# Residual and bias of the attention layer accumulated in PSUM by TensorE

## The edit

In the attention pass the buffers `r_s` move to PSUM (two tiles in place of `p_m`). TensorE accumulates, for each of the four tiles, the three heads' products, the identity times the residual tile, and a row of ones times the bias row. The stage `rows` of VectorE is gone; the norm's statistics (VectorE) and its scaling (ScalarE) read the PSUM tile. `multiply` now waits for the residual's load and for the norm of the block two before. The residual is loaded with a lag of one step in place of two.

```diff
@@ -1856,7 +1856,7 @@
                 self.x_s = [sb(f"{n}_x{s}", [P, G * D]) for s in (two if self.a else range(3))]
                 self.x_r = [sb(f"{n}_x_r{s}", [P, G * D]) for s in two] if self.a else self.x_s
                 self.x_beta = [sb(f"{n}_x_beta{s}", [P, G * D]) for s in range(4)]
-                self.r_s = [sb(f"{n}_r{s}", [P, G * D]) for s in two]
+                self.r_s = [ps(f"{n}_p_r{s}", [P, G * D]) if self.a else sb(f"{n}_r{s}", [P, G * D]) for s in two]
                 self.y_s = [sb(f"{n}_y{s}", [P, G * D]) for s in range(3)]
                 self.o_s = [sb(f"{n}_o{s}", [P, G * D]) for s in two]
                 self.g_s = [sb(f"{n}_g{s}", [P, G * H1]) for s in two]
@@ -1865,7 +1865,7 @@
                 self.p_o = ps(f"{n}_p_o", [P, G * P])
                 self.p_g = ps(f"{n}_p_g", [P, G * H1])
                 m = self.m
-                self.link, self.link_c = Steps(m.link, 2 if self.a else 1), Steps(m.link_c, 2)
+                self.link, self.link_c = Steps(m.link, 1), Steps(m.link_c, 2)
                 self.link_f, self.link_g = Steps(m.factor_step, 1), Steps(m.factor_step_b, 1)
 
             def base(self):
@@ -1890,8 +1890,7 @@
                     nc.sync.wait_ge(self.m.stored_b[s], blocks_in(self.r.blocks, s) * DMA)
 
             def stats_1(self, b):
-                if not self.a:
-                    self.link.at(b)
+                self.link.at(b)
                 nc.vector.wait_ge(self.m.rows_ready, b.n + 1)
                 self.n1.variance(self.link, self.r_s[b.s], b, self.m.varied)
 
@@ -2274,7 +2273,7 @@
                 u_t = [sb(f"u_t{h}", [D, SLOTS]) for h in range(3)]
                 firsts, joined = sb("firsts", [P, HD]), sb("joined", [P, HD])
                 p_t = [ps(f"p_t{i}", [P, SLOTS]) for i in range(3)]
-                p_m, p_c = ps("p_m", [P, SLOTS]), ps("p_c", [P, HD])
+                p_c, ones_row = ps("p_c", [P, HD]), sb("ones_row", [1, P])
 
                 def head(tile, c, h):
                     return tile[:, c * HD + h * D:c * HD + (h + 1) * D]
@@ -2334,7 +2333,7 @@
                             sp.wait_ge(summed, b.n + 1)
                             sp.dma_start(rows_a.rows(raw, b), split(acc[b.s4], P, CH, HD)).then_inc(raw_stored[b.s4], DMA)
 
-                        pipeline(sp, [(load, 0, NBA), (store_sums, 1, NBE), (load_again, 2, NBA), (n.store, 7, NBA),
+                        pipeline(sp, [(load, 0, NBA), (store_sums, 1, NBE), (load_again, 1, NBA), (n.store, 7, NBA),
                                       (n.store_next, 9, NBA)])
                         n.stores_done()
 
@@ -2373,18 +2372,8 @@
                             nc.vector.tensor_tensor(split(u[b.s], P, CH, HD), sums, split(own_w[b.s], P, CH, HD), ALU.add
                                                     ).then_inc(m.combined, 1)
 
-                        def rows(b):
-                            n.link.at(b)
-                            dve.wait_ge(m.multiplied, b.n + 1)
-                            if b.after(2):
-                                dve.wait_ge(m.normed, b.n - 1)
-                            v = split(n.r_s[b.s], P, CH)
-                            nc.vector.tensor_tensor(v, split(p_m, P, CH), row_of(gat_row, P, CH), ALU.add).then_inc(m.link, 1)
-                            dve.wait_ge(m.link, n.link.count())
-                            dve.wait_ge(m.loaded_b[b.s], (b.pair + 1) * DMA)
-                            nc.vector.tensor_tensor(v, v, split(n.x_r[b.s], P, CH), ALU.add).then_inc(m.rows_ready, 1)
-
-                        pipeline(dve, [(rows, 3, NBA), (n.stats_1, 3, NBA), (add_own, 1, NBA), (n.factors_2, 6, NBA), (n.gain, 5, NBA),
+                        nc.vector.memset(ones_row[:, :], 1.0).then_inc(prepared, 1)
+                        pipeline(dve, [(n.stats_1, 3, NBA), (add_own, 1, NBA), (n.factors_2, 6, NBA), (n.gain, 5, NBA),
                                        (n.add_x, 5, NBA), (n.stats_2, 5, NBA), (n.factors_1, 3, NBA), (n.out_rows, 8, NBA)])
 
                     @block.tensor
@@ -2406,14 +2395,19 @@
 
                         def multiply(b):
                             pe.wait_ge(m.evacuated, b.n + 1)
-                            if b.after(1):
-                                pe.wait_ge(m.rows_ready, b.n)
+                            pe.wait_ge(m.loaded_b[b.s], (b.pair + 1) * DMA)
+                            if b.after(2):
+                                pe.wait_ge(m.normed, b.n - 1)
                             for c in range(CH):
+                                r_c = n.r_s[b.s][:, c * D:(c + 1) * D]
                                 for h in range(3):
-                                    last = nc.tensor.matmul(p_m[:, c * D:(c + 1) * D], u_t[h][:, c * P:(c + 1) * P],
-                                                            head_w[:, h * D:(h + 1) * D], start=(h == 0), stop=(h == 2))
-                            last.then_inc(m.multiplied, 1)
-
+                                    nc.tensor.matmul(r_c, u_t[h][:, c * P:(c + 1) * P], head_w[:, h * D:(h + 1) * D],
+                                                     start=(h == 0), stop=False)
+                                nc.tensor.matmul(r_c, ident[:, :], n.x_r[b.s][:, c * D:(c + 1) * D], start=False, stop=False)
+                                last = nc.tensor.matmul(r_c, ones_row[:, :], gat_row[0:1, :], start=False, stop=True)
+                            last.then_inc(m.rows_ready, 1)
+
+                        pe.wait_ge(prepared, 1)
                         pipeline(pe, [(n.next_weight, 8, NBA), (n.turn_out, 7, NBA), (multiply, 2, NBA), (sum_tails, 1, NBA),
                                       (turn, 1, NBA)])
 
@@ -2435,7 +2429,7 @@
                         def evacuate(b):
                             act.wait_ge(m.turned, b.n + 1)
                             if b.after(1):
-                                act.wait_ge(m.multiplied, b.n)
+                                act.wait_ge(m.rows_ready, b.n)
                             for h in range(3):
                                 last = nc.scalar.copy(u_t[h][:, :], p_t[h][:, :])
                             last.then_inc(m.evacuated, 1)
```

## The computation

```python
xp = (x @ W).reshape(n, H, OUT)                      # H = 3, OUT = 128
# attn: softmax over the edges (and the loop) that end in a node
agg = segment_sum(attn[:, :, None] * xp[row2], col2, n)
y = (agg.reshape(n, H * OUT) + gat_bias) @ lin_W + lin_b
h = x + y
mu, var = h.mean(-1), ((h - mu) ** 2).mean(-1)
x_gat = (h - mu) * rsqrt(var + eps) * ln_g + ln_b
x = layernorm(x + x_gat)
```

## The kernel as it stood

| | |
|---|---|
| time, median of 3 runs | 11439.74 us (11438.87 to 11455.76) |
| profiled execution: time, span | 11440.46 us, 11438.5 us |
| busy in the whole span: TensorE, VectorE, ScalarE, GpSimd | 56%, 76%, 52%, 62% |
| attention pass | about 5900 to 7290 us of the span |
| busy in 6200 to 6900 us: TensorE, VectorE, ScalarE, GpSimd | 418.57, 675.24, 446.74, 490.17 us of 700 |
| granted TensorE clock in 6200 to 6900 us | 0.72 |

### One profiled run, no edit

How to read it: one execution, slowest core, us unless ns; L and a number is a source line. 1 busy time by engine, 2 the same in 40 slices (tenths; PEclk the granted TensorE clock), 3 DMA queues, 4 the chain that set the end, 5 groups by cost and what they waited for, 6 DMA issues and landing times. The chain is left out here.

```text
span 11438.5 us, 142984 instructions
## 1 busy us (share of the span) xinstructions
PE 6460.2 (56%) x32428; PEld 5355.3 (47%) x32428; DVE 8668.0 (76%) x34467; ACT 5958.9 (52%) x14065; POOL 7133.8 (62%) x6603
## 2 busy tenths in 40 slices
PE   6127666667774656677746555686400556677700
PEld 3016655556564555667735555574300234445500
DVE  8449899976667999899989999765544556799910
ACT  0016565657776999889846666422200112477710
POOL 5726533337776788676636667577777777533367
PEclk9569976678886555578867777655555556799955
DMA  3889866652223777634424444453322234566632
GB/s 95 268 290 314 281 235 237 234 167 74 75 75 117 222 219 219 185 130 143 141 83 139 138 138 138 128 146 95 73 48 45 67 81 132 153 202 199 199 99 81
DMA packets 1048017, 1746.43 MB, mean 153 GB/s; under 512 B 308046, under 2 KB 538249, under 8 KB 1047107
## 3 DMA queue, kind: packets, MB, share of 16 engines
q1 hardware_dynamic: 811264, 1412.97, 37.2%
q0 software_dynamic: 175936, 218.82, 9.2%
q10 hardware_dynamic: 59970, 105.49, 2.7%
HBM read 1013.98 MB, written 733.73 MB: 153 GB/s over the span
## 5 line engine op out<-in xcount | busy, mean ns | idle before, releaser
L1256 POOL DMA_INDIRECT g_got<-scaled,row_src x2352 | 2219.0, 943 | 1327.2 <-issue 697.6
L884 DVE SCALAR_TENSOR_TENSOR g_sums<-g_got,first,g_sums 128x128 f32<-128x128 f32 (+3 forms) x3136 | 878.1, 280 | 1024.5 <-DMA g_got<-scaled,row_src 1014.2
L596 PE MATMUL g_b_p_z<-sb_L_gnn_W,g_b_u_t 128*128 128x128 f32 (+2 forms) x4890 | 1102.7, 392 | 42.7 <-DVE g_b_z L1050 42.7
L1163 ACT COPY g_b_u_t<-g_b_p_t 128x1024 f32<-128x1024 f32 (+3 forms) x490 | 358.4, 731 | 1463.0 <-PE g_b_p_t L587 1308.4
L596 PEld LDWEIGHTS g_b_p_z<-sb_L_gnn_W,g_b_u_t 128*128 128x128 f32 x4890 | 936.6, 276 | 117.0 <-issue 90.8
L596 PE MATMUL g_a_p_z<-sb_L_gnn_W,g_a_u_t 128*128 128x128 f32 (+3 forms) x2574 | 660.3, 403 | 476.0 <-DVE g_sums L1053 167.0
L888 DVE SCALAR_TENSOR_TENSOR g_sums<-g_sums,cont,g_got 128x128 f32<-128x128 f32 (+3 forms) x3128 | 883.4, 282 | 0.0
L1256 POOL DMA_INDIRECT g_got<-wide,row_src x392 | 369.7, 943 | 715.4 <-DVE g_a_own L1018 587.6
L596 PEld LDWEIGHTS g_a_p_z<-sb_L_gnn_W,g_a_u_t 128*128 128x128 f32 (+1 forms) x2574 | 495.2, 272 | 644.0 <-ACT g_a_u_t L1163 486.5
L587 PE MATMUL g_b_p_t<-ident,g_b_own 128*128 128x128 f32 (+1 forms) x2445 | 490.4, 336 | 515.8 <-DMA g_b_own<-in_x 475.7
L2292 POOL DMA_INDIRECT gb_got<-x,row_src x392 | 540.3, 1378 | 240.4 <-POOLq L184 136.1
(11 more groups left out here) (479 smaller groups left out, 23106.0 us busy)
## 6 DMA issues: line engine op xcount, KB each, us to landing
raw<-gb_acc SPq DMA_DIRECT2D x98, 768.0 KB, 3.9
xs<-f_o ACTq DMA_DIRECT2D x97, 516.0 KB, 3.8
f_x<-in_x ACTq DMA_DIRECT2D x97, 512.0 KB
g_b_own<-in_x SPq DMA_DIRECT2D x97, 512.0 KB
wide<-g_b_o SPq DMA_DIRECT2D x97, 512.0 KB, 4.2
g_b_own<-wide SPq DMA_DIRECT2D x97, 512.0 KB
g_b_res<-in_x SPq DMA_DIRECT2D x97, 512.0 KB, 5.5
x<-g_b_o SPq DMA_DIRECT2D x97, 512.0 KB, 2.7
```

Of the source, the lines that this page charges most:

```text
L596: last = nc.tensor.matmul(dst_psum[0:p, q * g * width:(q * g + n) * width], turned_tile[0:n * k, q * P:q * P + p], weight[0:n * k, 0:n * w ...
L884: nc.vector.scalar_tensor_tensor(out=self.firsts, in0=new, scalar=first[:, col], in1=self.firsts, op0=ALU.mult, op1=ALU.add).then_inc(run_ ...
L1163: last = nc.scalar.copy(to, source)
L1256: pool.indirect_dma_start(got[b.s4][:, c * row:(c + 1) * row], None, table, bass.IndirectOffsetOnAxis(ap=index[:, b.n * CH + c:b.n * CH + ...
```

## Expected

The prediction took a ring of ScalarE and TensorE as the bound: 13.3 us at full clock plus 1.7 us at half rate, 15.0 us, 0.75 us over today's block. Over 98 blocks about +70 us: 11505 us, range 11360 to 11600 us.

## Timing with the edit

The kernel now needs 5.5% more time.

The kernel became slower: 12076.22 us (median of 8 runs, 12060.57 to 12084.97) beside 11445.77 us for the kernel before in 8 runs. The ratio is 1.0548, with a 95% interval of 1.0537 to 1.056. The forecast was 11505 us, in a range up to 11600 us: the side was right, the size was far off. The profiled span is 12073.8 us.

What follows compares the result with a forecast made beforehand.

Steps and rivals of the forecast that it cites:

- ring of ScalarE and TensorE: Attention pass, closed by a shared PSUM buffer: 13.3 us at full clock, 15.0 us with the half-rate start.
- VectorE's two additions: Attention pass, 0.68 and 0.69 us a block removed: some 134 us by VectorE's work alone, most not expected to arrive.
- The wait on the normalisation: Products of block b wait until ScalarE has normalised block b-2: 6.97 us from evacuation's start to normalisation's end.
- Products, identity and bias: TensorE's accumulation in each block: 40 records at 0.12 us each, 4.8 us at full clock.
- the clock rise after 3.4 us: TensorE resumes after the idle gap before the products; about the first 3.4 us at half rate add 1.7 us.
- The turn: TensorE turns the next block after the products: 12 records, 1.4 us; its end releases the next evacuation.
- The loads and the reads from PSUM: Residual loads one step earlier should not bind; PSUM reads were taken as neutral.
- The strongest other side: Clock stays at 2.4 GHz through products and turn: ring 13.3 us, kernel about 11350 us; faster by over 0.2%: chance 0.29.

## Looking back

### Why the side was right and the size wrong

The main cause of the loss is two new things together: a ring of ScalarE and TensorE (TensorE's products wait for a normalisation that stands late in ScalarE's order, and ScalarE waits for TensorE's turn), and inside it the bias as a product over one row, four times a block, with which TensorE stayed at its lower clock. Once round the ring took 20.7 us where a block had taken 14.2 us; over 98 blocks that makes the 630 us. With the normalisation moved to the head of ScalarE's step the kernel took 11290.01 us; with the bias product over 128 rows 11538.83 us; with both 11220.33 us; as changed 12076.22 us, and the kernel before 11432.51 to 11445.77 us. The wait by itself makes no loss: with the heads' products alone behind it, the kernel took 11385.36 us in a single run. With all 40 records behind it, but none over one row, 106 us of loss remain.

Point by point:

- *VectorE's two additions, 1.37 us a block, can at most give 134 us.* They went, but the bound was too low. With ring and one-row products out of the way the kernel was 212 us faster than before (11432.51 us in those runs). Part of VectorE's time before was not its own: the running sums took 6.1 us a block on average where GpSimd's operations ran beside them, and take 3.2 us when these fall elsewhere. How much of the 212 us the new order of ScalarE would bring without the change, no run shows.
- *The wait on the normalisation closes a ring, with 6.97 us of ScalarE in it.* Right: from the start of the evacuation to the end of the normalisation were 6.81 us, and 0.15 us more to the first product.
- *Products, identity and bias are 40 records of equal price, 0.12 us at full clock, 1.7 us more for the time at half clock: 6.5 us.* This is the step that failed. They took 10.88 us. All 40 ran at a granted clock of 0.50, with a gap of 0.22 us on either side of each one-row product, 1.8 us a block. I had put the one-row product at the price of a full one: at the same clock of 0.50 the ten records of a tile took 2.72 us with a one-row product in them and 2.14 us with 128 rows, 2.3 us a block. And I had let the clock rise after 3.4 us. In the kernel before it had stood at 0.50 for 3.4 us in one block (6513.6 to 6517.0 us), but for 6.8 us, a pause of 1.3 us among them, in the block ahead of that (6499.9 to 6506.8 us); in the kernel after it did not rise within the products at all. Of the 5.7 us by which the ring missed the forecast of 15.0 us, the products hold 4.4 us and the turn behind them 1.5 us; ScalarE's part was 0.2 us shorter. With the bias over 128 rows the products took 7.4 and 6.4 us in turns, which is near the 6.5 us of the forecast, and the kernel 11538.83 us, close to the 11505 us that I had forecast for the change.
- *The turn runs at full clock behind the products, 1.4 us.* It took 2.86 us, since the clock had not risen yet. With the bias over 128 rows it took 1.5 us.
- *The loads and the reads from PSUM are neutral.* Nothing speaks against it: a statistics operation took 286 ns from PSUM, 281 ns from SBUF, a normalisation 453 ns in place of 489 ns, and the early load did not keep the kernel with both edits, normalisation first and bias over 128 rows, from 11220.33 us.
- *The strongest other side: full clock throughout, a ring of 13.3 us, 11350 us.* The clock went the opposite way. The thought was not idle, though: with the heads' products alone, residual and bias left out, the ring took 13.7 us, though at half clock through nearly all the products.

That a one-row product is not priced like a full one can be read from its neighbours, all at a granted clock of 0.50: in the kernel after, 0.72 us pass from its start to the start of the next product (6513.02 to 6513.74), 0.22 us of them the gap; in the kernel with the bias over 128 rows it is 0.42 us (6515.95 to 6516.37). The Trainium skill, page "TensorE: Matmul & The Clock Gate", section "Why this matters for your kernels", says that a single product over 32 rows takes as long as one over 128. In this stream a product over one row took longer, by the gap above all; a product over 32 rows, or one by itself, no run here shows.

### What to carry to other kernels

Work moved to an engine with time to spare is free only if no wait comes with it: write down the ring that a shared buffer closes, in the order in which each engine works off its list, and look whether the engine that frees the buffer can do so earlier in its step; here one stage moved forward took the kernel from 12076.22 to 11290.01 us. Sums that lean on a clock must be made for both of its levels. A product over one row put between full ones is not a small product: try it over 128 rows padded with zeros (11538.83 us here), or put it once in front (11691.19 us).

### What the runs showed of the hardware that was not expected

- With one-row products between full ones the clock stayed down once it was down: 10.9 us of unbroken products at 0.50 in each of 34 blocks, where 40 full records saw it rise 3.8 or 6.1 us after their start. In 24 of the 34 blocks it rose after that, from the end of the turn to 2.4 us behind it, and in the other ten not at all. Such products don't pull it down at once: with the normalisation first, a whole block with the same one-row products ran at 1.00. Whether the rows or the gaps beside them keep it down, no run here tells apart.
- Turning does not stop the clock from rising. These windows of the kernel before (busy us of TensorE with its records first, granted clock third from the end) show TensorE idle, then at work on the twelve records of a turn and nothing else at a clock of 0.50, and then the clock at 1.00:

```profile
6508.97:6514.08 5.11, 0.00 (x0) 0.00 (x0) 4.90 (x11) 0.14 (x1) 4.35 (x4) 0.95 0.30 103
6514.09:6516.91 2.82, 2.82 (x12) 2.42 (x12) 2.68 (x13) 1.65 (x4) 2.08 (x2) 0.50 0.99 332
6517.00:6517.70 0.70, 0.00 (x0) 0.01 (x1) 0.67 (x4) 0.70 (x2) 0.00 (x0) 1.00 0.95 256
```

  The Trainium skill, page "TensorE: Matmul & The Clock Gate", section "Part 4: PE-mode transpose", states that the faster clock does not engage for turns; the rise behind a turn alone, and float32 turns at a granted clock of 1.00, 1.47 us for twelve of them (2.82 us at 0.50), say otherwise, and the measurement decides.
- VectorE's running sums are stretched by GpSimd. The timelines, first of the kernel before, where GpSimd's multiplications start at the same time and an addition of GpSimd follows:

```profile
6505.35 3.13 POOL L2312 TENSOR_TENSOR gb_own_w<-gb_a_x,weight_own 128x512 f32<-128x512 f32 x3 [3.65 <-DMA gb_a_x<-x]
6505.37 6.70 DVE L2353 SCALAR_TENSOR_TENSOR gb_acc<-gb_acc,cont 128x128 f32<-128x128 f32 x12
...
6508.45 1.31 POOL L1957 TENSOR_TENSOR gb_a_x_beta<-gb_a_x_r,row_L_gnn_ln_b 128x512 f32<-128x512 f32 x1
```

  and then of the kernel after, where GpSimd does nothing from 6502.55 to 6505.76 us:

```profile
6502.55 3.21 DVE L2352 SCALAR_TENSOR_TENSOR gb_acc<-gb_acc,cont 128x128 f32<-128x128 f32 x12
```

  The same twelve operations take 6.70 and 3.21 us. The Trainium skill, page "SBUF — State Buffer", section "Who interferes with whom", says that a VectorE instruction with two SBUF inputs contends with a GpSimd instruction that reads SBUF; the 3.49 us more beside 3.13 and 1.31 us of GpSimd agree, and so do 4.30 us (from 6507.07 us) beside one GpSimd addition of 1.32 us in the kernel with the bias over 128 rows. No run here moved GpSimd's work alone, so its share in the 212 us stays an estimate: at most 2.9 us a block, from the mean of 6.14 us before to the 3.21 us of the fastest kernel. A part of it came back elsewhere: there an addition of VectorE beside GpSimd's multiplications took 1.42 us, which had taken 0.69 us before.
